# Wide heads: another order of the steps within a turn

## The edit

Only the order of the steps within `turn` changes. Before: `col`, `col`, `row`, `row`, `bcast`, `values`, `sums`, `qk` of side 0, `onto`, `max_t`, `v`, `qk` of side 1, `recip`. After: `bcast`, `row`, `col`, `col`, `row`, `max_t`, `qk` of side 0, `v`, `qk` of side 1, `onto`, `values`, `sums`, `recip`. No step is added or taken away, and the shapes stay.

```diff
-            out.extend(("col", b, j, i // 8, i % 8) for i in (2 * d, 2 * d + 1))
-            next(rows, None)
-            next(rows, None)
         if due(self.BCAST):
             h, e = part(self.BCAST)
             out.append(("bcast", *self.of_half(h), e))
+        if m < 64:
+            next(rows, None)
+            out.extend(("col", b, j, i // 8, i % 8) for i in (2 * d, 2 * d + 1))
+            next(rows, None)
+            next(ahead, None)
+        out.extend(self.due)
+        self.due.clear()
+        if d == 0:
+            self.qk(m // 8 + 2, 0)
+        next(vs, None)
+        if m < 2 or 4 <= m < 6:
+            next(vs, None)
+        if d in (2, 4) and m // 8 + 2 < 8:
+            out.append(("round", 0, m // 8 + 2, d // 2 - 1))
+        if d == 2 and m // 8 + 2 < 8:
+            self.qk(m // 8 + 2, 1)
+        if due(self.BCAST + 1):
+            ho, eo = part(self.BCAST + 1)
+            out.append(("onto", *self.of_half(ho), eo))
+            if eo == 3:
+                out.append(("collect", *self.of_half(ho)))
         if 0 < m <= 64:
             (values, as before)
         h, x = part(self.SUMS)
-        if due(self.SUMS) and x == 0:
-            out.append(("sums", *self.of_half(h)))
-        (qk side 0, onto, collect, ahead, due, v, round, qk side 1: moved up)
         if due(self.SUMS):
+            if x == 0:
+                out.append(("sums", *self.of_half(h)))
             out.append(("recip", *self.of_half(h), x))
```

More of the change, by code:

```diff
@@ L953, in turn @@
         due = lambda late: 0 <= (m - late) // 4 < 16
[L954 to L958, removed]
-            out.extend(("col", b, j, i // 8, i % 8) for i in (2 * d, 2 * d + 1))
-            next(rows, None)
-            next(rows, None)
+        if d == 0 and m // 8 + 1 < 8:
+            out.append(("gates_of", *self.pair(m // 8 + 1)))
+        if d == 3 and 8 < m < 64:
+            out.append(("out_weights", b, j))
         if due(self.BCAST):
```

## The computation

```python
D, H, P, E, K, F = (128, 16, 64, 8, 2, 512)      # x: (4, 1024, 128)
def _moe_attn(x, Wq, Wk, Wv, Wo, Wsel_v, Wsel_o):
    q = _rope(jnp.einsum('bsd,hdp->bhsp', x, Wq))
    k = _rope(jnp.einsum('bsd,hdp->bhsp', x, Wk))
    gv = _gate(x, Wsel_v)
    v = jnp.einsum('bsd,bhse,hedp->bhsp', x, gv, Wv)
    att = jax.nn.softmax(jnp.einsum('bhsp,bhtp->bhst', q, k) / np.sqrt(P), axis=-1)
    o = jnp.einsum('bhst,bhtp->bhsp', att, v)
    go = _gate(x, Wsel_o)
    return jnp.einsum('bhsp,bhse,hepd->bsd', o, go, Wo)
```

## Where the time went without the edit

| | |
|---|---|
| time, median of 3 runs | 1583.13 us (1581.77 to 1611.63) |
| the profiled execution | 1586.98 us, span of its slowest core 1585.2 us |
| TensorE busy | 1285.7 us, 81% of the span |
| VectorE busy | 1059.7 us, 67% |
| ScalarE busy | 643.7 us, 41% |
| GpSimd busy | 583.6 us, 37% |
| 640 to 720 us of the span (turns of the wide heads) | TensorE 75.52, VectorE 58.73, ScalarE 23.19, GpSimd 43.90 us busy of 80, granted clock 1.00 |

### One profiled run, no edit

How to read it: one execution, slowest core, us unless ns; L and a number is a source line. 1 busy time by engine, 2 the same in 40 slices (tenths; PEclk the granted TensorE clock), 3 DMA queues, 4 the chain that set the end, 5 groups by cost and what they waited for, 6 DMA issues and landing times.

```text
span 1585.2 us, 16737 instructions; the slowest of 8 cores (1575.3 to 1585.2 us)
## 1 busy us (share of the span) xinstructions
PE 1285.7 (81%) x5108; PEld 524.5 (33%) x5146; DVE 1059.7 (67%) x1445; ACT 643.7 (41%) x1031; POOL 583.6 (37%) x347
## 2 busy tenths in 40 slices
PE   4788798753689899999999999995379995599699
PEld 1233233231323333333333333334124433122257
DVE  1788889948788676767777778875387732685112
ACT  5565766521223322322323232423226674157522
POOL 1556566721195555555564644550120000000000
PEclk9889999975799999999999999999679998689879
DMA  3447666520101201010101020100451000400000
GB/s 105 110 121 139 136 150 143 160 62 7 32 24 33 56 16 35 11 40 1 45 6 39 9 74 1 39 20 1 111 129 65 2 2 27 96 1 1 1 0 7
DMA packets 47796, 81.60 MB, mean 51 GB/s; under 512 B 10208, under 2 KB 17000, under 8 KB 47176
## 3 DMA queue, kind: packets, MB, share of 16 engines
q1 hardware_dynamic: 47712, 80.54, 20.6%
HBM read 68.47 MB, written 8.13 MB: 48 GB/s over the span
## 4 chain that ended last, share of the span: by engine, by line
PE 51%; DVE 13%; ACT 7%; issue 7%; POOL 2%; SPq 2%; DMA 2%; another core or an unknown queue 1%; DVEq 0%; POOLq 0%; ACTq 0%
PE ps L1340 7%; PE ps L1295 7%; PE ps L1313 7%; PE ps L1274 5%; PE ps L2289 4%; PE ps L2261 4%; PE ps L2242 3%; ACT shared L1465 3%; DVE n_MX L2423 3%; PE ps L2602 2%; PE ps L1267 2%; PE ps L2611 2%; PE ps L1299 2%; DVE s_MX L1637 2%; DVE ps L690 1%
## 5 line engine op out<-in xcount | busy, mean ns | idle before, releaser
L1870 POOL TENSOR_TENSOR s_PA<-s_PA,shared 128x1024 f32<-128x1024 f32 x96 | 229.0, 2385 | 80.0 <-ACT shared L1465 72.5
L1465 ACT ACTIVATE shared<-ps 128x1024 f32<-128x1024 f32 x128 | 130.9, 1024 | 271.3 <-PE ps L1299 268.3
L2423 DVE TENSOR_REDUCE n_MX<-ps 128x1 f32<-128x512 f32 (+1 forms) x320 | 173.1, 601 | 66.7 <-remote 22.0
L748 POOL TENSOR_TENSOR m_PR<-m_HH,m_CS 128x512 f32<-128x512 f32 x128 | 161.3, 1269 | 73.6 <-issue 35.2
L2358 ACT ACTIVATE n_P<-ps 128x512 f32<-128x512 f32 (+2 forms) x320 | 148.2, 535 | 66.8 <-PE ps L2264 43.3
L519 PE MATMUL ps<-m_PR,ident 128*128 128x512 f32 x256 | 143.4, 649 | 15.7 <-POOL m_PR L748 11.8
L1637 DVE TENSOR_REDUCE s_MX<-ps 128x2 f32<-128x1024 f32 x128 | 147.2, 1194 | 3.3 <-PE ps L1283 3.2
L1295 PE MATMUL ps<-s_QK 64*128 64x512 f32 x512 | 140.9, 626 | 6.1 <-DVE XTB L1629 2.4
L1629 DVE TENSOR_TENSOR XTB<-ps,s_GVJ 128x1024 f32<-128x1024 f32 x64 | 78.2, 1223 | 89.4 <-PE ps L1274 88.0
L1340 PE MATMUL ps<-s_OG,s_WO 128*128 128x512 f32 x256 | 127.4, 620 | 0.7 <-DVE s_OUTT L1681 0.5
L1313 PE MATMUL ps<-shared,s_V 128*64 128x512 f32 x512 | 127.3, 619 | 0.0
(11 more groups left out here) (357 smaller groups left out, 2009.0 us busy)
## 6 DMA issues: line engine op xcount, KB each, us to landing
m_CS<-m_rows_c SPq DMA_DIRECT2D x128, 256.0 KB, 4.1
m_BS<-m_rows_c SPq DMA_DIRECT2D x20, 256.0 KB, 6.9
s_WV<-in_s_v SPq DMA_DIRECT2D x8, 512.0 KB, 3.6
s_WO<-in_s_o SPq DMA_DIRECT2D x8, 512.0 KB, 3.9
g_w<-in_g_w SPq DMA_DIRECT2D x2, 2048.0 KB
s_TA<-XTB SPq DMA_DIRECT2D x56, 64.0 KB, 2.3
shared<-n_parts SPq DMA_DIRECT2D x5, 384.0 KB
n_KS<-n_parts SPq DMA_DIRECT2D x5, 384.0 KB
```

Source lines behind the costliest of these rows:

```text
L748: g.tensor_tensor(self.PR[n % 4][:, :], self.HH[n % self.NHH][:, :], self.CS[n % self.NCS][:, :], ALU.mult).then_inc(self.prod_done, 1)
L1465: s.activation(self.P[g % 4], ps, ACT.Exp).then_inc(*r.take(step))
L1870: g.tensor_tensor(PA, PA, P, ALU.add).then_inc(self.add_done, 1)
L2423: v.tensor_reduce(self.MX[:, q, hh, hp, t:t + 1], r.ap((*step, hh))[:, 0:width], AX.X, ALU.max).then_inc(*r.take((*step, hh)))
```

## Expected

The prediction took TensorE, busy in 94% of the turns, as the bound. Its terms, 30 + 20 + 15 + 8 - 28 + 5 = 50 us at most, were taken as 43 for overlap: 1626 us, range 1597 to 1656.

## Measured

The kernel now needs 5.4% more time.

The new order takes 1673.12 us (median of four runs, 1667.65 to 1750.67) against 1586.26 us for the kernel before in four: 1.0537 times as long, with a 95% interval of 1.0498 to 1.0576. The profiled execution took 1667.65 us, its slowest core (core 3) 1666.0 us. In one execution of the new order four cores ran at a lower clock (1750.67 us), and the ratios in this document leave such executions out.

A forecast was written before the change was run, and what follows sets the result against it.

The forecast's parts named there:

- A wait of 0.57 us before the broadcast goes in 55 turns: TensorE's wait before the broadcast, for the exponential two fills back, should go in some 55 turns: 28 us less.
- the 0.1 us that was to come back in each: Each turn, perhaps 0.1 us of the gain returns, as the second row scores now wait for the first maxima.
- OT, queued on GpSimd behind the rotation, holds the second column scores by 6 us in five turns: Turns d = 1: second column scores wait for the slot VectorE frees after OT, about 6 us, five turns, 30 us.
- The transposed maxima wait 2.8 us, seven times: After the last row scores: TensorE waits for a reduction and the minimum, 1.19 us each, with handovers; 20 us in all.
- The reciprocal behind the sums costs 1.1 us in 14 turns: At turn's end: first reciprocal, ahead of the next broadcast on VectorE, waits for ScalarE's copy of 0.60 us; 15 us.
- Less slack in the early turns and with the tables: 5 to 10 us: VectorE has less slack in the first eight turns and where the tables are made, put at 5 to 10 us.
- The sum is 50 us, of which some overlaps, so 43: Whole kernel: 30 + 20 + 15 + 8 - 28 + 5 = 50 us at most, taken as 43 for overlapping waits.

## Afterwards

### Why the prediction was wrong

The forecast was 1626 us (1597 to 1656), slower by 43 us; the kernel took 1673 us, slower by 87. The direction was right and every wait that it named came; the size was not right.

**The main cause** is that the new order makes TensorE wait for VectorE and GpSimd, in stretches of 3.4 to 7 us, and that most of these waits are followed by work at half clock. With two steps moved away from these results (the reciprocals ahead of the projections, the transposed maxima behind the output projection) and the values moved ahead of the value projection in every eighth turn, all three together, the kernel took 1600.8 us, a ratio to the kernel before of 1.0047 (0.9999 to 1.0095), where the full change has 1.0537. So the rest of the order costs 1% at most.

Step by step:

- *A wait of 0.57 us before the broadcast goes in 55 turns.* Right in the 40 middle turns: an undisturbed turn takes 8.87 us instead of 9.45, and the 0.1 us that was to come back in each did not. In the turns with the tables a wait of 0.72 to 2.27 us for the product of broadcast and output took its place. The sum has 28 us for this term, where 55 times 0.57 is 31.
- *OT, queued on GpSimd behind the rotation, holds the second column scores by 6 us in five turns.* Right: four times 1.04 + 4.5 us, once 1.03 + 7.03. A second chain ended 1.2 us earlier, VectorE's reciprocal behind a product that waits for the values; with the values moved ahead of it alone, the wait stayed (5.60 us), so the rotation is the one that releases. With the reciprocals moved ahead of projections and rotation the kernel took 1618.9 us, 54 less than the full change: the costliest step of those moved alone. The forecast missed a smaller wait of 0.97 us for the same product in each of the five turns d = 5.
- *The transposed maxima wait 2.8 us, seven times.* Right in kind, short in size: 3.45 us in each of the five middle turns, 1.94 and 3.13 in the two others. The minimum was taken at the 1.19 us that its row gave; it now took 1.90. Placing the maxima early in the order of before, with nothing else moved, cost 36 us (1625.4 us); placing them late in the new order gave 26 back.
- *The reciprocal behind the sums costs 1.1 us in 14 turns.* Right: 0.24 + 0.72 us.
- *Less slack in the early turns and with the tables: 5 to 10 us.* Too small. As a whole, with the one wait for the maxima in each, the early turns grew by 5.4 and those with the tables by 20.3 us, the latter with 7.9 us more of busy time in it. There VectorE's work for the tables comes on top of the turn's, and TensorE now waits right behind it (1.85 and 2.27 us for the product, and in turn 49, where no rotation holds OT, 1.03 + 3.42 us that the forecast had no term for).
- *The sum is 50 us, of which some overlaps, so 43.* For idle time alone the 50 were near: TensorE's idle time in these turns grew by 54.4 us. That is in part luck, as waits that had no term and a gain put too low made up for each other. Nothing overlapped; taking 7 off was wrong.
- **The step that failed: the sum had no term for TensorE's clock.** Its busy time for the same work grew by 22.2 us, and the sum priced waits of six microseconds as if the clock would stay. It went from 1.00 to 0.50 within a wait of 4.5 us, and the 3.9 us of work behind it ran at that lower level, 1.2 GHz. With the waits filled by matmuls that nobody reads, the clock in the 40 middle turns went back from 0.94 to 1.00 and the kernel took 1657.4 us, 16 less than the full change, although it did more. Without the 22.2 us the same waits would have given about 1645 us (an estimate: 1586 + 54.4 + 4.2, the last for what lies outside these turns).

The trace before showed it. In its 40 middle turns the granted clock was 1.00 and no wait longer than 2.4 us; but its early turns (values 1 to 8) stood at 0.92, and one of them has a wait of 3.8 us, where the clock is 0.50 behind the wait (473.05 to 476.66 us) and the same eight matmuls of the values take 3.68 us instead of 1.94:

```profile
471.89 1.22 PE L1283 MATMUL ps<-s_QKR 64*128 64x512 f32 x4 [3.81 <-DVE XTB L1629]
473.05 3.68 PE L1313 MATMUL ps<-shared,s_V 128*64 128x512 f32 x8
...
498.29 1.94 PE L1313 MATMUL ps<-shared,s_V 128*64 128x512 f32 x8
```

The Trainium skill, page "TensorE: Matmul & The Clock Gate", Part 1, "What's actually happening", says of the clock that "the default state is throttled, and activity releases the throttle". The kernel with its waits filled agrees: activity without any use kept the clock at 1.00.

Idle and busy time account for 76.6 us. The remaining 4.2 us between the two profiled spans lie before and after these turns; the first values began anywhere from 437.4 to 463.8 us over the profiled kernels here, and no run isolates that.

### What to carry to other kernels

A reordering that removes a short wait in every turn has to be read at its rare turns: find the steps that hang on a chain through two other engines (here a rotation before OT, a reduction and a minimum before a transpose) and ask where TensorE now meets them. Price a wait of TensorE of some microseconds twice, once for its length and once for the work behind it at the lower clock; in these runs the second part was 0 to 3 us, and here one long wait in the early turns of the trace before had shown it. And keep independent work of TensorE between a result's producer and its consumer: moving three kinds of step (the maxima later, the reciprocals and every eighth turn's values earlier) brought 1673 us back to 1601.

### What the hardware showed that was not expected

The minimum of the maxima is a VectorE operation on 128x16 elements with both inputs in SBUF, and its duration depends on GpSimd. Its instructions before and in the new order (duration min/median/max in ns):

```profile
L1647 DVE TENSOR_TENSOR s_MM<-s_MX x8: 175/1255/1269, 406.0 to 967.7; 128x16 f32<-128x16 f32 x8
```

```profile
L1646 DVE TENSOR_TENSOR s_MM<-s_MX x8: 176/1902/1911, 401.1 to 1044.4; 128x16 f32<-128x16 f32 x8
```

And the timeline of the new order around one of them:

```profile
669.58 4.83 POOL L1869 TENSOR_TENSOR s_PA<-s_PA,shared 128x1024 f32<-128x1024 f32 x2 [1.63 <-ACT shared L1464]
...
672.54 1.90 DVE L1646 TENSOR_TENSOR s_MM<-s_MX 128x16 f32<-128x16 f32 x1 [0.23 <-DVE s_MX L1636]
674.49 0.38 PE L1288 MATMUL ps<-ident,s_MM 128*16 128x128 f32 x1 [3.45 <-DVE s_MM L1646]
```

GpSimd's two additions (L1869) end at 674.41 us and the minimum at 674.44; the first minimum of the kernel, which ends before GpSimd starts, takes 0.18 us. So some 1.7 of the 3.45 us that TensorE waits are VectorE waiting for GpSimd. The kernel with the reciprocals first bears this out. There the minimum starts at 571.73 us, shortly before the first of two such additions (569.65 us, 4.84 us for both) is done; it takes 0.30 us, and TensorE waits 1.85 us instead of 3.45:

```profile
572.09 0.28 PE L1289 MATMUL ps<-ident,s_MM 128*16 128x128 f32 x1 [1.85 <-DVE s_MM L1647]
```

The Trainium skill, page "SBUF — State Buffer", "Who interferes with whom", states that a VectorE instruction with two SBUF inputs contends with a GpSimd instruction that reads SBUF, and calls the contention "an exclusive lock"; the durations of 0.18 to 1.90 us agree, though no run here took GpSimd's additions away.
